# The routed experts' down products with the weights as the loaded operand and y by channels, in a fused 4-layer network

## What was changed

The down product now loads w2 (64 columns of it) and moves 256 tokens, so that y comes by channels. The two hidden tiles of a group, a = 0 and a = 1, write partitions 0 to 63 and 64 to 127 of one PSUM bank, as two partial sums. ScalarE copies these to SBUF (`sum_copy`), and TensorE multiplies the copy, as the loaded operand, with two stacked identities (`twin`), which turns y to rows and adds the two halves (`rows`); `y_copy` then takes the rows out as before. ScalarE also copies the expert's w2 into a buffer of the block (`w2_fetch`), at an address from the sorted list. The six up tiles now have a bank each, y a single one instead of two. The down products of a block stand together, one step later; x is copied ahead of y.

```diff
@@ setup, banks @@
+            y_sum = sbl("routed_sums", [P, 2, BLK])
+            twin = sbl("routed_twin", [P, C])
+            w2_block = sbl("routed_w2", [P, 2, TILES0 * C])
-            XT, H1, H3, Y = 0, 1, 3, 5
+            H1, H3, XT, Y = 0, 3, 6, 7
@@ ScalarE @@
                     def y_copy(b, q):
                         if is_block(b):
-                            act.wait_ge(y_ps, b + 1)
+                            act.wait_ge(yt_ps, b + 1)
                             if b >= 4:
                                 act.wait_ge(given[q % 4], 32 * (b // 4))
-                            nc.scalar.copy(y_row[:, q % 4, :], ps[:, Y + q % 2, 0:2 * C]).then_inc(y_copied, 1)
+                            nc.scalar.copy(y_row[:, q % 4, :], ps[:, Y, BLK:BLK + 2 * C]).then_inc(rows_by_act, 1)
+                    def sum_copy(b, q):
+                        if is_block(b):
+                            act.wait_ge(y_ps, b + 1)
+                            if b >= 2:
+                                act.wait_ge(yt_ps, b - 1)
+                            nc.scalar.copy(y_sum[:, q % 2, :], ps[:, Y, 0:BLK]).then_inc(y_copied, 1)
+                    def w2_fetch(b, q):
+                        if is_block(b):
+                            e = act.value_load(owner[0:1, bass.ds(b, 1)], min_val=0, max_val=E - 1)
+                            if b >= 2:
+                                act.wait_ge(y_ps, b - 1)
+                            nc.scalar.copy(w2_block[:, q % 2, :],
+                                           w2[:, bass.ds(e * (TILES0 * C), TILES0 * C)]).then_inc(s_prepared, 1)
                     def step(b, q):
...
                             silu(b, q, 1)
-                        y_copy(b - 1, q + 3)
                         x_copy(b + 1, q + 1)
+                        sum_copy(b - 1, q + 3)
                         if is_block(b):
                             silu(b, q, 2)
+                        y_copy(b - 1, q + 3)
+                        w2_fetch(b, q)
@@ GpSimd: setup and scatter @@
+                    c.link(nc.gpsimd.tensor_tensor(twin[:, :], idn[:, 0:C], idn[:, C:P], ALU.add))
-                        pool.wait_ge(y_copied, b + 1)
+                        pool.wait_ge(rows_by_act, b + 1)
@@ TensorE @@
                     def up(b, q, n, e):
-                        if b * CH + n >= 2:
-                            pe.wait_ge(h_gated, b * CH + (n - 1))
+                        if b >= 1:
+                            pe.wait_ge(h_gated, (b - 1) * CH + (n + 1))
...
-                    def down(b, q, n, e):
-                        if n == 0 and b >= 2:
-                            pe.wait_ge(y_copied, b - 1)
-                        pe.wait_ge(h_gated, b * CH + (n + 1))
-                        for a in range(2):
-                            for h in range(2):
+                    def down(b, q):
+                        if b >= 1:
+                            pe.wait_ge(rows_by_act, b)
+                        pe.wait_ge(s_prepared, EXPED + b + 1)
+                        for n in range(CH):
+                            pe.wait_ge(h_gated, b * CH + (n + 1))
+                            for a in range(2):
                                 last = nc.tensor.matmul(
-                                    ps[:, Y + q % 2, h * C:(h + 1) * C],
-                                    hid[:, q % 2, n, a * BLK + h * P:a * BLK + (h + 1) * P],
-                                    w2[:, bass.ds(e * (TILES0 * C) + (2 * n + a) * C, C)],
-                                    start=(n == 0 and a == 0 and h == 0),
-                                    stop=(n == CH - 1 and a == 1 and h == 1), skip_group_check=True)
-                        if n == CH - 1:
-                            last.then_inc(y_ps, 1)
+                                    ps[a * C:(a + 1) * C, Y, 0:BLK],
+                                    w2_block[:, q % 2, (2 * n + a) * C:(2 * n + a + 1) * C],
+                                    hid[:, q % 2, n, a * BLK:(a + 1) * BLK],
+                                    start=(n == 0), stop=(n == CH - 1), skip_group_check=True)
+                        last.then_inc(y_ps, 1)
+                    def rows(b, q):
+                        pe.wait_ge(y_copied, b + 1)
+                        for h in range(2):
+                            last = nc.tensor.matmul(ps[:, Y, BLK + h * C:BLK + (h + 1) * C],
+                                                    y_sum[:, q % 2, h * P:(h + 1) * P], twin[:, :],
+                                                    start=True, stop=True)
+                        last.then_inc(yt_ps, 1)
                     def step(b, q):
...
                             up(b, q, 0, e)
+                            up(b, q, 1, e)
+                        turn(b + 1, q + 1)
                         if is_block(b - 1):
-                            down(b - 1, q + 3, 1, experts_of[b - 1])
-                        if is_block(b):
-                            up(b, q, 1, e)
-                        if is_block(b - 1):
-                            down(b - 1, q + 3, 2, experts_of.pop(b - 1))
-                        turn(b + 1, q + 1)
+                            down(b - 1, q + 3)
                         if is_block(b):
                             up(b, q, 2, e)
-                            down(b, q, 0, e)
+                        if is_block(b - 1):
+                            rows(b - 1, q + 3)
```

More of the change, by code:

```diff
@@ L1479, in routed_experts @@
             y_row = sbl("routed_rows", [P, 4, 2 * C])
+            y_sum = sbl("routed_sums", [P, 2, BLK])
+            twin = sbl("routed_twin", [P, C])
+            w2_block = sbl("routed_w2", [P, 2, TILES0 * C])
+            at["turns"] += NB
             CH = 3
@@ L1559, in silu @@
                             act.wait_ge(h_gated, b * CH + (n + 1 - CH))
-                        nc.scalar.activation(act_h[:, n, :], ps[:, H1 + (q + n) % 2, :], ACT.Silu,
+                        nc.scalar.activation(act_h[:, n, :], ps[:, H1 + n, :], ACT.Silu,
                                              scale=UNSCALE).then_inc(h_act, 1)
@@ L1582, in step @@
                             silu(b, q, 1)
-                        y_copy(b - 1, q + 3)
                         x_copy(b + 1, q + 1)
+                        sum_copy(b - 1, q + 3)
                         if is_block(b):
                             silu(b, q, 2)
+                        y_copy(b - 1, q + 3)
+                        w2_fetch(b, q)
+                    act.wait_ge(s_routing, OWNED)
+                    act.wait_ge(loaded["f"], want["f"])
                     x_copy(0, 0)
@@ L1781, in mul @@
                         last = nc.vector.scalar_tensor_tensor(
-                            hid[:, q % 2, n, 0:full], ps[:, H3 + (q + n) % 2, 0:full], UNSCALE,
+                            hid[:, q % 2, n, 0:full], ps[:, H3 + n, 0:full], UNSCALE,
                             act_h[:, n, 0:full], ALU.mult, ALU.mult)
@@ L1785, in mul @@
                             last = nc.vector.scalar_tensor_tensor(
-                                hid[0:C, q % 2, n, BLK:], ps[C:P, H1 + (q + n) % 2, BLK:], UNSCALE,
+                                hid[0:C, q % 2, n, BLK:], ps[C:P, H1 + n, BLK:], UNSCALE,
                                 act_h[0:C, n, BLK:], ALU.mult, ALU.mult)
@@ L1801, in _ @@
                         c.link(nc.vector.tensor_tensor(x_tok[:, s, :], x_tok[:, s, :], xn_tok[:, s, :], ALU.add))
-                        dve.wait_ge(rows_by_act, h + 1)
+                        dve.wait_ge(rows_by_act, NB + h + 1)
                         c.link(nc.vector.tensor_tensor(x_tok[:, s, :], x_tok[:, s, :], sq[:, s, :], ALU.add))
@@ L1851, in up @@
                             for w in range(1 if tail else 2):
-                                o = ps[:, (H1, H3)[w] + (q + n) % 2, a * BLK:(a + 1) * BLK]
+                                o = ps[:, (H1, H3)[w] + n, a * BLK:(a + 1) * BLK]
                                 col = e * (UP0 * P) + (2 * FULL0 if tail else w * FULL0 + 2 * n + a) * P
@@ L1874, in _ @@
-                    experts_of = {}
+                    def down(b, q):
[5 more added lines that the diff above has]
+                            for a in range(2):
+                                last = nc.tensor.matmul(
+                                    ps[a * C:(a + 1) * C, Y, 0:BLK],
[3 more added lines that the diff above has]
+                        last.then_inc(y_ps, 1)
@@ L1876, in step @@
+                    def rows(b, q):
[5 more added lines that the diff above has]
+                        last.then_inc(yt_ps, 1)
                     def step(b, q):
                         if is_block(b):
-                            e = experts_of[b] = pe.value_load(owner[0:1, bass.ds(b, 1)], min_val=0, max_val=E - 1)
+                            e = pe.value_load(owner[0:1, bass.ds(b, 1)], min_val=0, max_val=E - 1)
```

## What the kernel has to compute

```python
def L0_ffn(x, router_w, w1, w2, w3):      # x [T, 64], w1 and w3 [8, 682, 64], w2 [8, 64, 682]
    gates, experts = top2(softmax(x @ router_w.T))        # gates made to add to 1
    out = 0
    for k in range(2):
        e = experts[:, k]
        out += gates[:, k] * (silu(x @ w1[e].T) * (x @ w3[e].T)) @ w2[e].T
    return out
```

## Where the time went without the edit

| what | value |
|---|---|
| time, median of 3 runs | 1174.6 us |
| the profiled execution: its own time | 1177.15 us |
| its span | 1175.3 us |
| TensorE matmul busy, whole span | 895.5 us (76%) |
| VectorE, ScalarE, GpSimd busy | 738.3, 628.4, 286.3 us |
| granted TensorE clock, 262 to 316 us | 1.00 |
| granted TensorE clock, 343 to 370 and 370 to 397 us | 0.94, 0.82 |
| granted TensorE clock, 424 to 451 us | 1.00 |
| down matmuls (L1865) | 936 records, 200.1 to 460.3 us |
| gathers (L1616) | 78, the last starts at 425.5 us |
| scatters (L1624) | 78, 216.7 to 462.9 us |
| ScalarE idle before `y_copy` (L1575), until "remote" | 22.9 us, 22 times |
| TensorE idle before `up` (L1855), until ScalarE's x copy (L1568) | 27.5 us, 22 times |
| share of the 16 DMA engines, 262 to 289 and 316 to 343 us | 0.17, 0.08 |

### Profiler output for the unedited kernel

The page is one execution under the profiler, slowest core; times in us unless marked ns, Lnnn a source line. Parts: engine busy times, 40 slices in busy tenths (PEclk is TensorE's granted clock), DMA queues, the critical chain, the costliest instruction groups (busy, mean ns, idle before and its releaser), DMA issues. The chain is left out here.

```text
span 1175.3 us, 21314 instructions
## 1 busy us (share of the span) xinstructions
PE 895.5 (76%) x6760; PEld 601.0 (51%) x6760; DVE 738.3 (63%) x1956; ACT 628.4 (53%) x1295; POOL 286.3 (24%) x313
## 2 busy tenths in 40 slices
PE   4876155778889886185888897599685999976497
PEld 2765113677778786184666665344353344434332
DVE  7687797344333332766888887788777545544775
ACT  5543201344333332457888885578574677755354
POOL 2011304566655553313000000111123000005200
PEclk9686556799998998555999998799888899997799
DMA  3000542221000001100111110000100000000000
GB/s 121 1 0 0 83 88 49 55 77 32 16 21 16 18 14 49 42 37 10 49 43 54 51 39 28 1 1 1 42 14 1 1 1 0 0 1 21 1 1 37
DMA packets 25270, 32.66 MB, mean 28 GB/s; under 512 B 11582, under 2 KB 14665, under 8 KB 24814
## 3 DMA queue, kind: packets, MB, share of 16 engines
q1 hardware_dynamic: 20206, 27.50, 8.3%
q0 software_dynamic: 4992, 4.22, 1.5%
HBM read 19.31 MB, written 4.91 MB: 21 GB/s over the span
## 5 line engine op out<-in xcount | busy, mean ns | idle before, releaser
L1781 DVE SCALAR_TENSOR_TENSOR routed_hid_stage<-ps,routed_act_stage 128x512 f32<-128x512 f32 (+1 forms) x117 | 70.4, 603 | 166.2 <-ACT routed_act_stage L1560 147.3
L1855 PE MATMUL ps<-routed_x_stage,w_sb 128*128 128x256 f16 x858 | 124.8, 287 | 35.5 <-ACT routed_x_stage L1568 27.5
L1560 ACT ACTIVATE routed_act_stage<-ps 128x512 f32<-128x512 f32 x117 | 70.2, 601 | 135.2 <-PE ps L1855 102.2
L1865 PE MATMUL ps<-w_sb,routed_hid_stage 128*128 x936 | 126.4, 279 | 4.5 <-issue 4.4
L1865 PEld LDWEIGHTS ps<-w_sb,routed_hid_stage 128*128 128x128 f32 x936 | 119.9, 200 | 6.9 <-issue 4.5
L1120 ACT ACTIVATE hid_stage<-ps,b_col_sb 128x512 f32<-128x512 f32 x192 | 116.2, 696 | 0.2 <-PE ps L1071 0.2
L1855 PEld LDWEIGHTS ps<-routed_x_stage,w_sb 128*128 x858 | 86.0, 104 | 55.6 <-issue 40.3
L1616 POOL DMA_INDIRECT routed_got_stage<-expert_rows,take_stage x78 | 83.9, 1076 | 81.1 <-DVE give_stage L1756 57.6
L1624 POOL DMA_INDIRECT expert_out<-routed_rows_stage,give_stage x78 | 78.3, 1004 | 87.9 <-ACT routed_rows_stage L1575 59.0
L1071 PE MATMUL ps<-x_sb,w_sb 128*128 (+1 forms) x384 | 96.1, 395 | 3.5 <-ACT hid_stage L1120 3.5
L412 POOL TENSOR_TENSOR st_sb<-st_sb,neg_half_sb 128x4 f32 (+1 forms) x32 | 37.5, 1173 | 250.7 <-DVE st_sb L407 250.7
(11 more groups left out here) (396 smaller groups left out, 1854.4 us busy)
## 6 DMA issues: line engine op xcount, KB each, us to landing
w_stage_sb<-f_w SPq DMA_DIRECT2D x32, 176.0 KB
x_sb<-w_sb SPq DMA_DIRECT2D x16, 256.0 KB, 2.4
rt_sb<-vals_stage SPq DMA_DIRECT2D x16, 256.0 KB, 2.3
rel_bias_sb<-bias_bands SPq DMA_DIRECT2D x16, 128.0 KB
w_stage_sb<-f_w SPq DMA_DIRECT2D x14, 128.0 KB, 3.0
w_sb<-f_w SPq DMA_DIRECT2D x1, 1536.0 KB
routed_got_stage<-expert_rows,take_stage POOLq DMA_INDIRECT x78
expert_out<-routed_rows_stage,give_stage POOLq DMA_INDIRECT x78
```

Of the source, the lines that this page charges most:

```text
L1560: nc.scalar.activation(act_h[:, n, :], ps[:, H1 + (q + n) % 2, :], ACT.Silu, scale=UNSCALE).then_inc(h_act, 1)
L1781: last = nc.vector.scalar_tensor_tensor(hid[:, q % 2, n, 0:full], ps[:, H3 + (q + n) % 2, 0:full], UNSCALE, act_h[:, n, 0:full], ALU.mult, ...
L1855: last = nc.tensor.matmul(o, w16[:, part, bass.ds(col, P)], xb[:, q % 2, :], start=(part == 0), stop=(part == 1))
L1865: last = nc.tensor.matmul(ps[:, Y + q % 2, h * C:(h + 1) * C], hid[:, q % 2, n, a * BLK + h * P:a * BLK + (h + 1) * P], w2[:, bass.ds(e * ...
```

## A guess before measuring

It took an indirect-DMA queue to bound blocks with gathers (about 6.7 us, unchanged) and TensorE the last 7, saving 4 to 6 us in all: 1174.6 - 5 gives about 1169 us, 8 times in 10 between 1145 and 1184.

## Timing with the edit

Slower: a run takes 0.7% more time than it did.

The kernel after took 1184.1 us (median of 19 runs, 1176.5 to 1193.5) against 1176.7 us of the kernel before beside it (19 runs). The ratio is 1.007, with a 95% interval of 1.0044 to 1.0095: slower by 0.7%, some 8 us. The profiled execution took 1187.5 us with a span of 1185.5 us.

The account below looks back on a forecast made before the run.

Parts of the forecast that it names:

- some 5 us won in the last seven blocks: Last 7 of 39 blocks, after the last gather: 0.5 to 1 us saved in each, 4 to 6 us in all.
- the change acts on two stretches, one ruled by TensorE and one not: After the last gather TensorE runs without a gap, 5.04 us a block; while gathers run, 6.77 us with TensorE idle 1.29.
- the y copy waits for the scatter of four blocks earlier: Blocks with gathers: y copy waits 1.62 us for that scatter, in a DMA queue taking four indirect DMAs in 6.77 us.
- the stretch would stay at 6.7 us: Blocks with gathers: about 6.7 us each as before, since less TensorE work opens only more idle time.
- the time would be near 1135 us if the y copy's wait were no queue limit: Faster case, blocks with gathers: 30 blocks lose up to 1.3 us each; no chance of its own given.
- twelve new records take 1.5 us: New down products: float32 matmuls with 256 moving columns cost 0.12 us a record, as two array halves overlap.
- the down products cost 3.0 us and would fall to 2.0: TensorE per block: three groups of about 1.0 us become 1.5 plus 0.5 for the rows; block 4.0 to 4.5 us.
- The clock as the strongest way to the slower side: Blocks with gathers: clock halved in a third makes 10 blocks about 2 us longer, 1190 us; no own chance given.

## Afterwards

### Why the prediction was wrong

The prediction was 1169 us from a base of 1174.6 us, a ratio of 0.995, with 0.48 on faster. Measured were 1184.1 us against 1176.7, a ratio of 1.007 (1.0044 to 1.0095).

The main cause: in the stretch that makes up most of the stream TensorE's work doesn't set the pace. Its finished matmuls are told late, by up to 5.8 us, while GpSimd issues indirect DMAs back to back, and a block lasts as long as the loop of y copy (ScalarE taking a block's rows out for the scatter), four DMAs and late signal. With the gathers behind the first eight blocks left out, the kernel before ran 1117.3 us (5.04 us a block instead of 6.73) and the kernel after 1127.2 us (5.22 us instead of 6.99). So there was nothing to gain there by less TensorE work; and the change made the loop longer, 6.99 instead of 6.73 us between scatters, 7.3 of the 11.2 us lost in the profiled stream. Nor was there a gain elsewhere: where TensorE does set the pace, the new block is the longer one by 0.2 us, 1.1 us in the last six blocks. The other 2.8 us, up to block 4, are not explained. The forecast had nothing for the stretch with gathers and some 5 us won in the last seven blocks.

- **That the change acts on two stretches, one ruled by TensorE and one not: right.** With gathers a block took 6.73 us in the mean, without them 5.04 us, and a shorter down product could give nothing in the first.
- **That the y copy waits for the scatter of four blocks earlier, in a queue that takes four DMAs in 6.77 us: wrong, and the step that failed.** The trace before had the refutation. GpSimd issues the four in 5.0 us and then idles 1.77 us for the y copy. The y copy at 311.17 would wait for the scatters issued at 285.01 and 286.33; their semaphore had its last rise at 288.50, 22.7 us before, and in each of the 28 blocks with gathers it lay over 20 us before. And the program makes no y copy wait for a scatter before block 4, yet block 3's waits already:

```profile
236.72 0.27 ACT L1575 COPY routed_rows_stage<-ps 128x128 f32<-128x128 f32 x1 [0.90 <-remote]
```

  What it waited for was the down products' own signal, which rose 0.02 us before it, 2.2 us late in both blocks. With one of a block's two gathers left out, so with three DMAs a block, the kernel before ran an even 5.9 us a block, where such a queue would give 5.1.
- **That the stretch would stay at 6.7 us "as before": wrong, as a consequence.** A wait for an old scatter doesn't move when new work is put in front of the y copy. A loop through a late signal does. The sum copy (out of PSUM, the matmuls' result memory, for the turning) and the turning product put two more hand-overs between the down products and the y copy, one of ScalarE to TensorE and one back, and the y copy now comes at other places of GpSimd's run. Where it comes inside the run, eight DMAs follow without a gap and the next scatter comes 7.6 to 9.6 us later: 7 of 28 times. In the one looked at, TensorE's signals came 3.7 to 5.8 us late. With the old down products, and y copied ahead of the third silu as before, it was once and an even 6.87 us; with the new products and x at the same place 6 times and 7.01 us. With the old down products in the change's full order the runs joined once, but the y copy stood behind a silu (ScalarE's activation of the hidden values) that the late signal held: 7.16 us, more than with the whole change. So the order alone is enough for a loss of this size. That the hand-overs add to it is not shown: runs that join often come with the new products only (7 and 6 of 28, against one in every other kernel with all gathers), but the mean block, 6.99 and 7.01 us, stays below those 7.16 us.
- **That the time would be near 1135 us if the y copy's wait were no queue limit: wrong.** The condition was met, but the loop through the late signal holds no TensorE work that could be cut, so the 1.3 us a block weren't there to be won.
- **That twelve new records take 1.5 us: right.** They took 1.52 us, so two halves of the array do overlap. The Trainium skill, TensorEngine Tiling (Array Packing), "When to Use Tiling", names this swap of loaded and moving operand with two column tiles for a side of 64; the trace agrees, 24 records in 2.52 us became 12 in 1.45.
- **That the down products cost 3.0 us and would fall to 2.0, for a block of 4.0 to 4.5 us: wrong in size.** The 1.00 us of a group of eight contains the tail of its last matmul, which overlaps the next group; from start to start it was 0.84, 2.52 us for three. The new product with the turning and its gap is 2.33. And the sixteen up matmuls that now stand in a row take 2.05 instead of 1.75 us. Without gathers the block is 5.22 us instead of 5.04, and in the last blocks, where the whole forecast gain of 4 to 6 us was to come from, six blocks lost 1.1 us. The w2 copy and the sum copy on ScalarE took 0.51 and 0.39 us, as reckoned.
- **The clock as the strongest way to the slower side: partly there.** The granted clock was 0.90 instead of 0.96 over the stretch with gathers. TensorE stood idle from 311.10 to 315.78; the clock was 1.00 from 305 to 313 us and 0.50 from 314 to 320 us, and sixteen up records that take 2.2 us at 1.00 took 3.6 us (316.68 to 320.30). With the even blocks of the old products and x and y in their old places it was 0.99, and that kernel was slower than before too (ratio 1.0044, 1.0004 to 1.0085), so a loss doesn't need the clock. How much of the 7.3 us it holds isn't separated.

### What to carry to other kernels

Before an engine's work is cut, leave out what seems to pace it and see what the stretch falls to; here a few lines would have shown 5.04 against 6.7 us, and that less matmul work could gain nothing. Do the same with the kernel after: its 5.22 us show that it wasn't even shorter where TensorE rules. Where GpSimd issues indirect DMAs without a gap, look in the trace whether TensorE's signals rise only 1.7 to 1.9 us after the last one's start, as here; if so, put nothing that can be held between such a signal and the next run of DMAs (the held silu cost 0.49 us a block), and look for runs that join. The cost of a group of matmuls is the distance from its start to the next group's start, not its length in the row, and matmuls moved next to each other may run at another pace than among others.

### What the runs showed of the hardware

- TensorE's semaphores rose up to 5.8 us after the matmuls' recorded ends while GpSimd issued indirect DMAs back to back. Outside the stream the median was 0.01 us and none of some 980 was over 0.05 us, though plain DMAs ran there too.
- It depends on where in the run a completion falls. In the kernel before, 230 to 428 us, the completions told within 0.1 us and those told later were, by the DMA of a block that had started last: 25 and 1 for the first, 4 and 5 for the second, 3 and 67 for the third, 10 and 30 for the fourth. The late ones rose most often 1.7 to 1.8 us after the start of a DMA. With two DMAs to a block (no gathers) 169 were told at once and 4 late in the same window.
- What holds them (the writing of descriptors, the DMAs' own signals, or something else) no run here shows; leaving gathers out took both their issue and their transfers away.
